# Attention: queries turned once and the maxima's rows sent in by DMA; one ring of four work banks, four score banks; the row table zeroed from ScalarE's queue

**Trace summary.** One profiled execution on the slowest core, in us unless ns is written; L12 is line 12 of the kernel. 1 busy time (PEld: TensorE's weight loads), 2 busy tenths in 40 slices (PEclk: granted clock), 3 DMA queues, 4 the chain that ended last, 5 costly groups with the idle time before them and its releaser, 6 DMA issues. The chain is left out here.

```text
span 3072.5 us, 61855 instructions
## 1 busy us (share of the span) xinstructions
PE 2580.7 (84%) x19340; PEld 2231.9 (73%) x19340; DVE 1766.5 (57%) x5311; ACT 1514.8 (49%) x3525; POOL 635.2 (21%) x593
## 2 busy tenths in 40 slices
PE   7789999999998939995999999999799954199991
PEld 6667777777776729994777777777699943199991
DVE  6655555455553736555656656666355555377775
ACT  4445766666664424441465565556422221177770
POOL 0000000000000553333122112112100048634441
PEclk9868988888888859997799998999899965599995
DMA  5310000000000243321222222200100012367767
GB/s 167 112 60 1 0 0 0 0 0 0 0 0 4 73 114 97 123 96 36 68 70 70 66 70 70 69 29 9 46 18 22 14 28 66 91 206 216 217 201 229
DMA packets 156581, 211.99 MB, mean 69 GB/s; under 512 B 52809, under 2 KB 129373, under 8 KB 150622
## 3 DMA queue, kind: packets, MB, share of 16 engines
q1 hardware_dynamic: 96830, 170.23, 17.7%
q0 software_dynamic: 53856, 35.43, 4.9%
q10 hardware_dynamic: 5824, 5.46, 0.6%
HBM read 118.92 MB, written 86.11 MB: 67 GB/s over the span
## 5 line engine op out<-in xcount | busy, mean ns | idle before, releaser
L870 DVE TENSOR_REDUCE neg_max_a<-work_a 111x2 f32<-111x444 f32 (+2 forms) x896 | 427.5, 521 | 318.7 <-PE work_a L583 317.4
L741 ACT ACTIVATE probs_a<-score_t_a 111x446 f32<-111x446 f32 (+2 forms) x768 | 359.5, 525 | 38.8 <-PE score_t_a L610 32.4
L583 PE MATMUL work_a<-k_t_a,q_first_a 128*111 128x444 f32 (+2 forms) x896 | 362.1, 468 | 0.0
L610 PE MATMUL score_t_a<-q_shift_a,k_t_a 128*111 128x112 f32 (+3 forms) x1536 | 348.6, 344 | 0.0
L554 PE MATMUL work_a<-ident_r_a,qpad_a 111*128 111x112 f32 x1536 | 277.2, 303 | 28.6 <-DVE qpad_a L877 11.7
L554 PEld LDWEIGHTS work_a<-ident_r_a,qpad_a 111*128 111x128 f32 x1536 | 237.2, 211 | 71.1 <-DVE neg_max_a L870 42.6
L578 PE MATMUL work_a<-mask_s_a,ident_bf 111*128 111x444 bf16 (+3 forms) x896 | 270.5, 311 | 20.2 <-DVE neg_max_a L870 15.0
L607 PE MATMUL score_t_a<-mask_t_a,ident_bf 111*128 111x224 bf16 (+3 forms) x1024 | 270.7, 308 | 17.6 <-ACT vaug_a L733 17.6
L281 POOL TENSOR_TENSOR ln_rstd_a<-ln_var_eps_a,ln_minus_half_a 111x3 f32<-111x3 f32 x32 | 27.8, 870 | 1230.5 <-DVE ln_var_eps_a L270 1230.5
L610 PEld LDWEIGHTS score_t_a<-q_shift_a,k_t_a 128*111 128x111 f32 x1536 | 276.5, 219 | 7.4
L721 ACT CAST k_t_a<-work_a 64x333 fp32r<-64x333 f32 x384 | 165.7, 432 | 185.2 <-PE work_a L554 183.0
(11 more groups left out here) (263 smaller groups left out, 6522.3 us busy)
## 6 DMA issues: line engine op xcount, KB each, us to landing
raw_e<-in_e_w_dram SPq DMA_DIRECT2D x37, 1026.0 KB
top_x_rows<-switch_zeros SPq DMA_DIRECT2D x6, 5683.1 KB
img<-in_x_dram SPq DMA_DIRECT2D x48, 384.0 KB, 3.3
raw_e<-in_f_w_dram SPq DMA_DIRECT2D x8, 2052.0 KB
x_now_e<-top_x_rows SPq DMA_DIRECT2D x37, 289.1 KB
y_c<-top_y_rows SPq DMA_DIRECT2D x32, 288.0 KB
switch_x_rows<-switch_zeros SPq DMA_DIRECT2D x1, 5328.0 KB
switch_y_rows<-xs_d SPq DMA_DIRECT2D x8, 666.0 KB
```

The source lines that it names most:

```text
L583: pe.matmul(both[0:TT], q_first[u % 4][:, TT * i:TT * i + TT], k_t[:, first:first + w, K0[i]:K0[i] + NK[i]], start=False, stop=True, skip_ ...
L610: got = pe.matmul(score_t[k][:, at:at + NQ[j]], k_t[:, key(u, w), TT * j:TT * j + TT], q_shift[:, u, TT * j:TT * j + NQ[j]], start=False, ...
L741: act.activation(probs[p % 3][:, k, 0:n], score_t[k][:, 0:n], ACT.Exp, scale=SCALE)\
L870: dve.tensor_reduce(m[:, i, which[0]:which[0] + w], src[0:TT, 0:w * NK[i]].rearrange("p (h k) -> p h k", h=w), AX.X, ALU.max, negate=True) ...
```

**Timings so far.**

- time, median of 3 runs: 3061.66 us (3060.27 to 3065.68)
- the profiled execution: 3074.21 us, span 3072.5 us
- TensorE busy: 2580.7 us (84%)
- VectorE, ScalarE busy: 1766.5 us (57%), 1514.8 us (49%)
- stretch 691 to 768 us (attention 0): TensorE, VectorE, ScalarE busy: 71.81, 39.87, 49.00 of 77 us
- stretch 1690 to 1767 us (attention 1): the same: 71.83, 47.47, 44.39 of 77 us
- granted TensorE clock in these two: 0.87 and 0.90

**Task.**

```python
# layer 0: causal attention, low-rank projections
c_q = x @ W_dq; Q = (c_q @ W_uq).reshape(B, S, 16, 16)
c_kv = x @ W_dkv; K = (c_kv @ W_uk).reshape(...); V = (c_kv @ W_uv).reshape(...)
scores = einsum('bqhd,bkhd->bhqk', Q, K) / sqrt(16); scores = where(causal, scores, -inf)
out = einsum('bhqk,bkhd->bqhd', softmax(scores), V)
...
# layer 1: 4 key/value heads, rotary positions, a window of 128 keys
q, k = _rope(q), _rope(k); k = repeat(k, 4); v = repeat(v, 4)
mask = (j > i) | (j < i - 127); scores = where(mask, -1e30, einsum(q, k) * 0.25)
out = einsum('bhqk,bhkd->bhqd', softmax(scores), v)
...
# layer 1 experts: each token's top 2 of 6 experts; the kernel sends tokens to a table of rows, zeroed beforehand
```

**Change tried.**

- The queries are turned once, into `q_t`, which both scores read. The first scores find zeros in the rows of the maxima. When the maxima of four pairs are complete, VectorE cuts them into high and low parts (`max_cut`), one unit of three matmuls with 16 columns of weights turns them (`turn_maxima`, in slots 11 and 15), ScalarE copies the 16 rows to `max_rows`, and SyncE's queue sends them in eight small transfers into rows 48, 49, 112 and 113 of `q_t`.
- The three work banks and the two of the weighed sums become one ring of four, which the weighed sums (W) and their turning back (B) take in turn with the rest; second scores have four banks.
- The row table is zeroed from ScalarE's queue, 19 tiles of 111 rows in slot 4 of each element and 5 tiles at the end, where SyncE's queue had 51 tiles in six transfers and 3 in the last.
- The memset of `qpad`'s columns 48 and 49 for each element is gone.

```diff
+    def __init__(self, banks, units, own=()):
+        self.counted = [bool(w) and u not in own for u, w in units]
+        self.real = sum(self.counted)
...
-    SHIFT_AT = [8, 9, 10, 11, 12, 13, 14, 15]
+    SHIFT_AT = [11, 15]
...
+    BANKS, SCORE_BANKS = 4, 4
+    units, heads_units, of_slot = [], [], []
     for s in range(SLOTS):
+        heads_units += [(f"W{g}", "A") for g in at(WEIGH_AT, s)] + [(f"B{g}", "D") for g in at(BACK_AT, s)]
+        units += [(f"W{g}", "A") for g in at(WEIGH_AT, s)] + [(f"B{g}", "D") for g in at(BACK_AT, s)]
+        start = len(units)
+        if s == 1:
+            units += [(f"X{i}", "AD") for i in range(NT)]
+        if s == 2 and not window:
+            units += [("C", "AD")]
+        if s == 3:
+            units += [(f"QK{i}", "D" if window else "AD") for i in range(NT)]
         for u in at(FIRST_AT, s):
             units += [(f"S{u}_{k}", "D") for k in range(len(SCORE_UNITS))]
         for p in at(PAIRS_AT, s):
             units += [(f"TK{p}", "A")] * (p in K_TILES) + [(f"TQ{p}", "A")]
-        units += [(f"R{p}", "A") for p in at(SHIFT_AT, s)]
+        units += [(f"M{g}", "A") for g in at(SHIFT_AT, s)]
+        of_slot.append([u for u, _ in units[start:]])
     units += [(f"V{i}", "A") for i in range(NT)]
...
-    while len(units) % 3:
+    while len(units) % BANKS:
         units.append(("unused" + str(len(units)), ""))
-    ring = Ring(3, units)
+    ring = Ring(BANKS, units, [u for u, _ in heads_units])
+
+    def pass_over(eng, engine, rnd, names):
+
+        n = sum(engine in ring.who[ring.at[u]] for u in names)
+        if n:
+            eng.wait_ge(drained[engine], ring.drained(rnd, ring.at[names[-1]], engine) - n)
+            credit(eng, drained[engine], n)
 
...
-    q_first = [sb(f"q_first{i}" + L, [P, SP1], F32R) for i in range(4)]
-    q_shift = sb("q_shift" + L, [P, 8, SP1], F32R)
+    q_t = sb("q_t" + L, [P, 8, SP1], F32R)
+    max_rows = [sb(f"max_rows{i}" + L, [16, SP1], F32) for i in range(2)]
 
 
     k_t = sb("k_t" + L, [P, KH, SP1], F32R)
-    neg_max = [sb(f"neg_max{i}" + L, [TT, NT, 2], F32) for i in range(2)]
+    neg_max = [sb(f"neg_max{i}" + L, [TT, NT, 4, 2], F32) for i in range(2)]
...
+        CLEAR = (next_table.experts * next_table.region + S) // TT
+        CLEARED = CLEAR // B
...
-    work = [ps(f"work{i}" + L, [P, 512], F32) for i in range(3)]
-    score_whole = [ps(f"score_t{i}" + L, [P, 512], F32) for i in range(3)]
-    score_t = [t[0:TT] for t in score_whole]
-    heads_t = ps("heads_t" + L, [P, 512], F32)
-    heads = ps("heads" + L, [TT, NT, 4, 32], F32)
+    work = [ps(f"work{i}" + L, [P, 512], F32) for i in range(BANKS)]
+    score_whole = [ps(f"score_t{i}" + L, [P, 512], F32) for i in range(SCORE_BANKS)]
...
+    def score_bank(u, k):
+
+        return score_whole[(3 * u + k) % SCORE_BANKS]
...
-                total = next_table.experts * next_table.region + S
-                for k, at_row in enumerate(range(0, total, next_table.region)):
-                    n = min(next_table.region, total - at_row)
-                    sp.wait_ge(ln.xn_ready, NT * (2 * k + 1))
-                    sp.dma_start(next_table.x_rows[at_row:at_row + n, :].rearrange("(t p) d -> p t d", p=TT),
-                                 next_table.zeros[:].to_broadcast([TT, n // TT, next_table.width])).then_inc(rows_cleared, 16)
-                sp.wait_ge(rows_cleared, 16 * (k + 1))
             else:
...
+            with sp.Fori(0, B) as b:
+                for g in range(2):
+
+                    sp.wait_ge(rows_taken, 2 * b + g + 1)
+                    for k in range(8):
+                        row = 48 + 64 * (k % 2)
+                        sp.dma_start(q_t[:].bitcast(F32)[row:row + 2, 4 * g + k // 2, 0:S], max_rows[g][2 * k:2 * k + 2, 0:S])\
+                            .then_inc(rows_placed[g], 16)
+            for g in range(2):
+                sp.wait_ge(rows_placed[g], 128 * B)
 
...
-                    pe.matmul(both[0:TT], q_first[u % 4][:, TT * i:TT * i + TT],
+                    pe.matmul(both[0:TT], q_t[:, u, TT * i:TT * i + TT],
...
-            def turn_shifted(n, p):
-                pe.wait_ge(max_placed, 8 * n + p + 1)
-                turn(n, f"R{p}", qpad, 2 * p)
+            def turn_maxima(n, g):
+                pe.wait_ge(max_low, 2 * n + g + 1)
+                out = free(n, f"M{g}")
+                for i in range(NT):
+                    got = pe.matmul(out[0:16, PADT * i:PADT * i + PADT],
+                                    max_cut[:, i, g].rearrange("p u r s -> p (u r s)").bitcast(F32R), ident_r[:, :],
+                                    start=True, stop=True)
+                got.then_inc(filled, 1)
 
             def scores(b, u):
 
...
+                if u % 4 == 0:
+                    pe.wait_ge(rows_placed[u // 4], 128 * b + 128)
...
-                pe.wait_ge(exp_done, 24 * b + 3 * (2 * g + 1) + 6)
-                pe.wait_ge(heads_t_taken, 4 * b + g + 1)
+                pe.wait_ge(exp_done, 24 * b + 3 * (2 * g + 1) + 3 + SCORE_BANKS)
+                heads_t = free(b + 1, f"W{g}")
...
-                pe.wait_ge(heads_t_taken, 4 * b + g + 2)
-                pe.wait_ge(heads_done, 4 * b + g + 1)
+                pe.wait_ge(drained["A"], ring.drained(b + 1, ring.at[f"W{g}"], "A"))
+                heads = free(b + 1, f"B{g}")
                 for i in range(NT):
-                    got = pe.transpose(heads[:, i].rearrange("p h c -> p (h c)"), out_t[g % 2][:, TT * i:TT * i + TT],
+                    got = pe.transpose(heads[0:TT, P * i:P * i + P], out_t[g % 2][:, TT * i:TT * i + TT],
                                        c.ident[:, :])
...
+                    if window:
+                        pe.wait_ge(pads_made, NT * n + NT)
+                    else:
+                        pe.wait_ge(drained["D"], ring.drained(n, ring.at[f"QK{NT - 1}"], "D"))
...
-                act.copy(q_first[p % 4][:, 0:S].rearrange("p (i t) -> p i t", i=NT), tiles_of(src)).then_inc(drained["A"], 1)
-
-            def turn_shifted(n, p):
-                src = bank(n, f"R{p}")
-                act.copy(q_shift[:, p, 0:S].rearrange("p (i t) -> p i t", i=NT), tiles_of(src)).then_inc(drained["A"], 1)
+                act.copy(q_t[:, p, 0:S].rearrange("p (i t) -> p i t", i=NT), tiles_of(src)).then_inc(drained["A"], 1)
+
+            def turn_maxima(n, g):
+                if not (isinstance(n, int) and n == 0):
+                    act.wait_ge(rows_placed[g], 128 * n)
+                src = bank(n, f"M{g}")
+                act.copy(max_rows[g][:, 0:S].rearrange("p (i t) -> p i t", i=NT), tiles_of(src)[0:16])\
+                    .then_inc(drained["A"], 1)
+                act.wait_ge(drained["A"], ring.drained(n, ring.at[f"M{g}"], "A"))
+                act.sem_inc(rows_taken, 1)
...
-                act.copy(out_t[g % 2][:], heads_t[:, 0:S]).then_inc(heads_t_taken, 1)
+                act.copy(out_t[g % 2][:], work[ring.bank(f"W{g}")][:, 0:S]).then_inc(drained["A"], 1)
+
+            def clear_rows(at_row, tiles):
+                act.dma_start(next_table.x_rows[bass.ds(at_row, TT * tiles), :].rearrange("(t p) d -> p t d", p=TT),
+                              next_table.zeros[:].to_broadcast([TT, tiles, next_table.width])).then_inc(rows_cleared, 16)
...
+                    if window and n is not None and s == 4:
+                        clear_rows(TT * CLEARED * n, CLEARED)
...
+            if window:
+                clear_rows(TT * CLEARED * B, CLEAR - CLEARED * B)
+                act.wait_ge(rows_cleared, 16 * (B + 1))
...
-                    got = dve.tensor_tensor(qpad[:, i, :, 32:48].bitcast(F32R), q, qpad[:, i, :, 0:16], ALU.subtract)
-                    if not window:
-                        got.then_inc(drained["D"], 1)
-                    dve.memset(qpad[:, i, :, 48:50], 0.0).then_inc(pads_made, 1)
+                    dve.tensor_tensor(qpad[:, i, :, 32:48].bitcast(F32R), q, qpad[:, i, :, 0:16], ALU.subtract)\
+                        .then_inc(drained["D"] if not window else pads_made, 1)
 
             def maxima(n, u):
-                m = neg_max[u % 2]
+                g, at_pair = u // 4, u % 4
                 for k, (i, which) in enumerate(SCORE_UNITS):
                     src = bank(n, f"S{u}_{k}")
                     w = len(which)
-                    dve.tensor_reduce(m[:, i, which[0]:which[0] + w],
+                    dve.tensor_reduce(neg_max[g][:, i, at_pair, which[0]:which[0] + w],
                                       src[0:TT, 0:w * NK[i]].rearrange("p (h k) -> p h k", h=w),
                                       AX.X, ALU.max, negate=True).then_inc(drained["D"], 1)
+                if at_pair < 3:
+                    return
                 dve.wait_ge(drained["D"], ring.drained(n, ring.at[f"S{u}_{len(SCORE_UNITS) - 1}"], "D"))
-                a, z = heads_of(u)
-                dve.tensor_copy(qpad[:, :, a:z + 1, 48].bitcast(F32R), m[:]).then_inc(max_high, 1)
```

(73 more changed lines are left out.)

5 lines of the change are left out of this document (1 added, 4 removed).

**Predicted.** It took TensorE, busy some 93%, to bound both attentions, with VectorE setting the pace at element ends. Terms -79 + 38 - 15 + 10 gave -46 us, taken as -55 since 79 is a floor: 3007 us, range 2950 to 3062.

**Effect.** Change in run time: -3.5%.

The changed kernel takes 2955.7 us (median of 4 runs, 2954.32 to 2956.08), where the kernel before took 3062.01 us beside it: a ratio of 0.965, with a 95% interval of 0.9634 to 0.9667, so 106 us less.

A forecast was written before the change was run, and what follows sets the result against it.

The forecast's parts named there:

- The fourth bank returns about 15 us, with VectorE's smaller work: In both attentions: VectorE's smaller work of placing maxima and the fourth bank together return about 15 us.
- at least 79 us off TensorE: In both attentions: 768 turnings removed save 105 us, new turnings of maxima cost at most 26, leaving at least 79.
- 38 back at the ends of the 32 elements: At element ends, at VectorE's pace: removed turnings mostly become waiting for last maxima, about 1.2 us per element, 38 us.
- The small transfers have half an iteration to land: Maxima's rows sent into the turned queries: half an iteration is available for landing; no cost was given in the sum.
- The harm of zeroing from ScalarE, 10 us: Attention 1: zeroing issues hold ScalarE where TensorE waits for spread queries anyway, 0.6 us harm per element, 10 us.
- the way to a slower kernel: Attention 1: ScalarE held 9.2 us in each of 16 elements, 147 us against 55 gained, 3154 us; slower chance 0.09.
- the 4.6 us that its number of tiles suggested: Zeroing in attention 1: 19 tiles would hold ScalarE 4.6 us, scaled from 51 tiles holding SyncE's queue 12.5 us.

**Why the direction was right and the size was half.**

The prediction gave 3007 us, 55 less, in a range of 2950 to 3062; the kernel became 106 us faster, 2955.7 us. That this lies inside the range, by 6 us, is in part luck, for steps of the sum missed both ways. The main cause is one that it had as a small term: the ring of four PSUM banks in place of three. With the new banks alone, and the queries still turned twice, the kernel was already 83 us faster (2974.09 beside 3056.81 us). In the profiled executions attention 0 was 99.8 us shorter, attention 1 17.2, and what follows it 16.3 longer. With the queries turned once and the old banks it was 16 us faster (3040.55 us, with an interval of 10 to 44 us less). Both of these kernels zero the row table from ScalarE's queue, and attention 0 holds none of that zeroing. Of the banks it is the work ring: with three score banks and a ring of four the kernel took 2980.49 us, with four score banks and a ring of three 3112.25 us, beside 3063.26. In both, the weighed sums and their turning pass through the ring too, which in the kernel before had banks of their own.

**"The fourth bank returns about 15 us, with VectorE's smaller work" was the step that failed.** No reason stood behind the 15. What one reads as a wait in the rows was small: TensorE's weight loads in attention 0 stopped 165 times behind VectorE's maxima and 80 times behind ScalarE's copies, 0.35 us each, 86 us in all, much of it hidden behind the matmul before. With the new banks and nothing else of TensorE's work changed these were 53 us, the new stops for the division and the weighed sums counted in. But the granted clock went with it. A mean clock c over a stretch T means that T x (1 - c) is what TensorE's half-speed spells add, if it is busy in them, and the rest is the time at full clock. In attention 0, from the first copy of the queries to the last (the clock has two digits, so each product is good to 4 us):

| kernel | us | clock | T x (1 - c) | rest |
|---|---|---|---|---|
| before | 743.6 | 0.84 | 119 | 625 |
| turned twice, new banks | 643.8 | 0.94 | 39 | 605 |
| turned twice, ring of four, three score banks | 649.7 | 0.93 | 45 | 604 |
| turned twice, ring of three, four score banks | 759.1 | 0.83 | 129 | 630 |
| turned once, old banks | 692.1 | 0.88 | 83 | 609 |
| changed kernel | 649.1 | 0.89 | 71 | 578 |

The row of the queries turned once is that of the kernel's fastest execution, 3004.39 us beside a median of 3040.55.

The new banks alone take 20 us of full-speed time, near the 15 that were given, and by this product 80 us of half speed. The product may overstate what comes back: four executions of one program, the queries turned once on the old banks, differ by 21 to 27 us for a hundredth of mean clock where a hundredth of the span is 30 us. By that measure the half speed is worth 55 to 71 us (an estimate). TensorE's busy time on the same 5091 matmuls fell by 87.3 us (696.65 to 609.32). Before the change, one element of attention 0 had two slow spells (1.2 GHz, the lower level, is a granted clock of 0.50); the windows of its trace from 693.7 us on:

```profile
693.70:702.10 8.40, 6.73 (x45) 5.00 (x45) 7.17 (x25) 3.21 (x8) 0.19 (x1) 0.99 0.00 0
702.10:727.70 25.60, 24.55 (x222) 18.71 (x222) 12.87 (x40) 20.36 (x48) 0.66 (x1) 1.00 0.00 0
727.70:735.00 7.30, 7.16 (x36) 5.81 (x34) 2.80 (x8) 4.28 (x10) 0.00 (x0) 0.53 0.00 0
735.00:738.00 3.00, 2.76 (x22) 2.27 (x25) 1.58 (x5) 1.90 (x5) 0.00 (x0) 1.00 0.00 0
738.00:742.00 4.00, 4.00 (x33) 2.24 (x33) 1.15 (x3) 1.38 (x4) 0.00 (x0) 0.57 0.00 0
```

With the new banks alone an element had one, of 3 us in this one and of 6.8 us in the one before it:

```profile
669.80:676.60 6.80, 6.12 (x34) 5.40 (x32) 2.61 (x10) 5.26 (x12) 0.85 (x1) 0.50 0.00 0
...
682.80:712.20 29.40, 27.85 (x252) 21.61 (x251) 20.41 (x63) 21.04 (x50) 0.00 (x0) 1.00 0.00 0
712.20:714.40 2.20, 1.60 (x12) 1.38 (x12) 1.56 (x7) 1.47 (x4) 0.11 (x1) 0.93 0.00 0
714.40:717.40 3.00, 2.97 (x17) 2.66 (x17) 1.06 (x3) 2.07 (x4) 0.74 (x1) 0.50 0.00 0
717.40:728.00 10.60, 10.60 (x107) 7.99 (x105) 4.47 (x15) 9.28 (x23) 0.00 (x0) 0.99 0.00 0
```

The spells come behind stretches in which TensorE made short stops, for banks in the kernel before, for VectorE and ScalarE at the end of an element in both; with fewer stops there is less half speed. With a ring of three the clock of attention 0 is 0.83 to 0.84, with four 0.93 to 0.94, on the same matmuls. The Trainium skill, "TensorE: Matmul & The Clock Gate", section "A second HAM failure mode: psum-queue depth-cycling", tells of a kernel that cycled through PSUM banks and stopped so briefly and often between groups that the clock went to and fro between half and full; by that, the traces here agree, with their clock down near 0.50 in the spells above and at 1.00 between them. That time goes with the clock apart from any edit is seen in the kernel with queries turned once on old banks: it ran in 3002.7 us at a mean clock of 0.865 and in 3037.9 us at 0.848. Why a given stop lets the clock fall and another does not was not tested.

**Turning the queries once: the mechanism held, and what it gave back was larger.** The sum had at least 79 us off TensorE and 38 back at the ends of the 32 elements, 41 net. It gave 16 us on the old banks and 22 on the new ones (the ratios 0.9723 and 0.9650). The full-speed time came nearly as forecast: on the new banks it fell by 27 us in attention 0 (605 to 578) and by 16 in attention 1 (593 to 577). But there the end of an element goes at VectorE's pace, as predicted: TensorE waited 53.0 us in all for the cut maxima, 30 waits of up to 1.9 us, where 38 were given and 11.7 us of such waits stood in the kernel before. And behind such a stop came 7.5 us near half clock; an element of the changed kernel:

```profile
690.00:717.80 27.80, 27.20 (x243) 20.46 (x241) 17.22 (x45) 20.57 (x48) 0.00 (x0) 1.00 0.00 0
717.80:719.90 2.10, 0.37 (x3) 0.14 (x4) 1.87 (x6) 0.00 (x0) 0.00 (x0) 1.00 0.01 4
719.90:727.40 7.50, 6.77 (x38) 6.10 (x39) 2.88 (x11) 5.33 (x12) 0.85 (x1) 0.54 0.01 4
```

The second turnings had filled this place with work. The clock of attention 0 is 0.89 and not 0.94, 32 us more in the table's column of half speed. Some 11 of them are no slower work: they lie in the single new wait of 22 us, in which TensorE had nothing to do:

```profile
200.80:223.00 22.20, 0.09 (x2) 0.04 (x2) 1.53 (x7) 0.47 (x2) 0.85 (x1) 0.52 0.15 52
```

The other 21 are half speed returned, and attention 0 is no shorter than with the banks alone (649.1 and 643.8 us). That the stop is what lets the clock fall was not tested apart.

**"The small transfers have half an iteration to land" was wrong.** TensorE waited 62.9 us for them. In attention 1 the first second scores of an element wait for all eight transfers of the first four pairs, and each issue holds SyncE's queue for 0.563 us, 4.5 us for eight. The timeline has ScalarE's copy of the rows, and then TensorE:

```profile
1682.80 0.43 ACT L771 COPY max_rows_a<-work_a 16x333 f32<-16x333 f32 x1 [0.84 <-PE work_a L619]
```

```profile
1692.27 0.47 PE L643 MATMUL score_t_a<-mask_t_a,ident_bf 111*128 111x238 bf16 x2 [2.83 <-DMA q_t_a<-max_rows_a]
```

9.0 us pass from the end of the copy to the scores, and the last 2.8 of them TensorE has nothing else to do. Sixteen such waits are 40.8 us. With a semaphore for each pair, and every transfer kept, they vanish and the kernel takes 2922.13 us beside 3056.81, by the ratios some 30 less than the changed kernel. The other 22.1 us are one wait in attention 0, behind the zeroing of the first table on the same queue; to issue the rows earlier left 17.2 us of it, and the kernel's ratio (0.9627) within the interval of the changed one's. The Trainium skill, "DMA: Bandwidth & Descriptors", section "Queues, rings and completion order", says that each DMA engine takes the descriptors of a ring in their order; the landing right after the zeroing's last bytes agrees.

**The harm of zeroing from ScalarE, 10 us, came in size but not where it was put, and the way to a slower kernel did not come.** An issue of 19 tiles held ScalarE's queue for 254 ns in the median, not the 4.6 us that its number of tiles suggested from the 12.5 us of 51 tiles, and not 9.2 us. The scale by tiles was wrong in the trace of the kernel before already: its seven issues took 0.27, 2.48, 7.35, 12.47, 16.03, 21.02 and 24.60 us, in the order of time, and the last and longest was the transfer of 3 tiles. The first and the last:

```profile
L417 SPq DMA_DIRECT2D top_x_rows<-switch_zeros x1: 270/270/270, 1449.8 to 1449.8; - x1
...
L417 SPq DMA_DIRECT2D top_x_rows<-switch_zeros x1: 24602/24602/24602, 1991.3 to 1991.3; - x1
```

Each was issued 88 to 91 us after the one before, about what 5683 KB take at some 65 GB/s (an estimate), so a queue that was still full is the likely reason; it was not tested. What the move did cost is the end of attention 1, which now waits for the last 557 KB: the dense MLP's first load is issued 12.0 us after attention 1's last copy, 2.2 before, and TensorE waits 21.0 us for the MLP's first input where it waited 12.7. In all seven kernels that zero from ScalarE this wait is 21.0 to 22.8 us, so 8 to 10 us of harm. No kernel was run that differs in the zeroing alone.

Over both attentions, by the same product and the profiled executions, the full-speed time fell by 47 us in attention 0 and 38 us in attention 1 (683.0 x 0.90 = 615 to 655.6 x 0.88 = 577), and half speed by 48 us in the first, while it rose by about 10 in the second: 123 us. The stages around them, 7 us shorter ahead of attention 1 and 11 longer behind it, bring this to the 118 us between the spans. So the range held the time with misses that pulled apart: the clock that the ring of four gave back, and the waits and half speed that the new way of placing the maxima cost.

**What to carry to other kernels.**

Where TensorE is nearly full and the trace still has many stops of 0.3 to 0.5 us for a PSUM bank, price the ring's depth by the granted clock of that stage and not by the stops: here one more bank took 20 us of full-speed time and 55 to 80 us of half speed. Work taken off TensorE just ahead of a wait on another engine becomes one long stop, and the clock may be lost behind it; other work of TensorE's put there might save it, which no run here tried. When rows are sent by several small transfers, count the issues one after the other, and let each consumer wait for its own. When a bulk transfer is moved to another queue, look at its last piece: here 557 KB, issued at the very end of a stage, held the next one 8 us.

**What the hardware showed that was not expected.**

- Four executions of one program differed by up to 39 us in span (3002.7 to 3042.1 us) with the mean granted clock, 0.865 to 0.848; what set them apart is not shown.
- A small transfer of 2.6 KB took SyncE's queue 0.563 us to issue, and one of 2117 KB took ScalarE's 0.254 us. One of 334 KB took SyncE's 24.60 us at the end of a row of large ones, and one of 5328 KB, earlier in the same execution, 0.47 us.
- Transfers issued 21.65 us earlier, behind a transfer of 5328 KB that was still moving on their queue, let their reader start only 4.64 us earlier.
